# Dropping the products of constants between the 16 tiles of the first ranking in a graph stack kernel

### Which function is being tuned?

```python
def _topk_pool(x, A, p):
    score = jnp.tanh(x @ p / jnp.linalg.norm(p))
    k = int(np.ceil(RATIO * x.shape[0]))        # 1024 of 2048 at the first level
    vals, perm = jax.lax.top_k(score, k)
    xn = x[perm] * vals[:, None]
    An = A[perm][:, perm]
    return (xn, An, perm)

x = _bn(jax.nn.relu(_gcn(x, adj, conv_w[0], conv_b[0])), bn_g[0], bn_b[0])
for i in range(1, DEPTH + 1):
    A2 = _augment(A)                            # (A + I)(A + I), diagonal zeroed
    x, A, perm = _topk_pool(x, A2, pool_w[i - 1])
    x = _bn(jax.nn.relu(_gcn(x, A, conv_w[i], conv_b[i])), bn_g[i], bn_b[i])
```

### Which lines change?

Ahead of the products of a tile of the first ranking, the three products of constants (tiles 0 to 7) or two (tiles 8 to 12) are no longer issued: 8 x 3 + 5 x 2 = 34. Those ahead of the ranking (20 ahead of the scores, 9 by `rank0`) and the 10 behind it, ahead of `perm`, stay, and so does all of the deeper levels, where `skip_product` issues real work.

```diff
                 ranks = aux(f"rank{l}")
                 for t in range(TL[l]):
                     if not nat_in_pooling(l, t) and TL[l] - t > 3:
-                        if l == 0:
-                            idle_product("perm0", 0, 3 if TL[l] - t > 8 else 2)
-                        else:
+                        if l:
                             skip_product(2)
                     if t in SUMMED_BY_ACT[l]:
                         pe.wait_ge(*at("masked", l, SUMMED_BY_ACT[l].index(t) + 1))
```

### Where does the old version spend its time?

How to read it: one execution, slowest core, us unless ns; L and a number is a source line. 1 busy time by engine, 2 the same in 40 slices (tenths; PEclk the granted TensorE clock), 3 DMA queues, 4 the chain that set the end, 5 groups by cost and what they waited for, 6 DMA issues and landing times.

```text
span 739.0 us, 9880 instructions
## 1 busy us (share of the span) xinstructions
PE 695.4 (94%) x3579; PEld 375.6 (51%) x3579; DVE 256.8 (35%) x689; ACT 215.4 (29%) x424; POOL 168.5 (23%) x156
## 2 busy tenths in 40 slices
PE   8999999999998999899999999987998889998998
PEld 4556554465544655444444446544554544444445
DVE  4766776043359633100000001160214135226601
ACT  3876633121117833101000002343023232112301
POOL 2999900000004417121100000013200370000000
PEclk9999999999999999999999997999999999999999
DMA  9556189999300862597445027829415595096601
GB/s 315 191 214 218 67 323 404 354 338 309 94 0 2 309 272 75 126 240 174 96 120 126 29 30 236 304 112 370 145 43 172 193 352 216 23 409 246 241 0 58
DMA packets 83910, 139.38 MB, mean 189 GB/s; under 512 B 37928, under 2 KB 63424, under 8 KB 80288
## 3 DMA queue, kind: packets, MB, share of 16 engines
q1 hardware_dynamic: 75936, 107.53, 43.8%
q0 software_dynamic: 7936, 31.34, 11.7%
HBM read 101.34 MB, written 48.00 MB: 202 GB/s over the span
## 4 chain that ended last, share of the span: by engine, by line
PE 72%; DVE 10%; DMA 7%; ACT 7%; issue 2%; POOL 1%; SPq 0%; DVEq 0%; ACTq 0%; POOLq 0%
PE ps L1872 22%; PE ps L1566 14%; PE ps L1523 7%; PE ps L1755 4%; PE ps L1951 4%; PE ps L1456 4%; PE ps L1519 3%; PE ps L1686 2%; PE ps L1704 2%; DMA a_rows<-big 2%; PE ps L1552 2%; ACT mid L921 1%; PE ps L1463 1%; DMA big<-adj_unit,perm 1%; DMA features<-big 1%
## 5 line engine op out<-in xcount | busy, mean ns | idle before, releaser
L1872 PE MATMUL ps<-big 128*128 (+1 forms) x768 | 166.7, 379 | 4.5 <-DVE big L1358 2.5
L1566 PE MATMUL ps<-big,mid 128*128 128x512 f16 (+1 forms) x576 | 127.1, 379 | 2.1 <-DVE mid L1082 1.7
L1872 PEld LDWEIGHTS ps<-big 128*128 (+1 forms) x768 | 74.9, 98 | 94.2 <-issue 5.0
L779 ACT ACTIVATE mid<-ps 128x512 f32<-128x512 f32 (+2 forms) x49 | 27.7, 590 | 236.7 <-PE ps L1872 139.5
L1566 PEld LDWEIGHTS ps<-big,mid 128*128 128x128 f16 (+1 forms) x576 | 56.0, 98 | 68.7 <-issue 4.6
L1099 DVE SCALAR_TENSOR_TENSOR big<-ps,big 128x512 f16<-128x512 f32 x64 | 41.9, 686 | 22.8 <-ACT big L815 22.4
L1463 PE MATMUL ps<-ident,ones 128*128 128x512 f16 x183 | 45.9, 393 | 3.5 <-POOL plus_s L632 2.5
L1523 PE MATMUL ps<-mid 128*128 128x512 f32 x96 | 49.1, 594 | 0.0
L1481 PE MATMUL ps<-big 128*128 128x512 f16 x192 | 47.6, 393 | 0.0
L662 POOL TENSOR_TENSOR mid<-mid 128x2048 f32<-128x2048 f32 x10 | 45.3, 4526 | 0.0
L1755 PE MATMUL ps<-mid,big 128*128 128x512 f32 (+1 forms) x84 | 41.8, 601 | 2.2 <-ACT big L888 1.4
(11 more groups left out here) (217 smaller groups left out, 804.6 us busy)
## 6 DMA issues: line engine op xcount, KB each, us to landing
big<-adjT_part SPq DMA_DIRECT2D x16, 2048.0 KB, 15.0
adjT_part<-big SPq DMA_DIRECT2D x8, 2048.0 KB, 21.8
mid<-in_adj SPq DMA_DIRECT2D x12, 1024.0 KB, 5.0
res<-in_adj SPq DMA_DIRECT2D x4, 1024.0 KB, 4.9
a1T_rows<-mid SPq DMA_DIRECT2D x8, 512.0 KB, 2.7
a_rows<-big SPq DMA_DIRECT2D x8, 512.0 KB, 2.7
x_nat<-in_x SPq DMA_DIRECT2D x4, 256.0 KB, 7.8
features<-mid SPq DMA_DIRECT2D x1, 1024.0 KB, 26.4
```

The lines of the kernel that those rows point to most:

```text
L779: bk.read(nc.scalar.activation(dst, src, ACT.Copy, **kw), stage, i)
L1566: ins = T.matmul(ps[:, q, :], xx[:, k, :], atp[j][:, k, q * 512:(q + 1) * 512], start=start and n == 0, stop=stop and n == len(pairs) - 1, ...
L1872: ins = T.matmul(ps[:, bk.bank(f"sel0_{c}_{half}"), :], sel_b[c % 3][jb][:, k, :], sel_l[jl][:, k, half * 512:(half + 1) * 512], start=sta ...
```

### What were the times without the change?

| | before |
|---|---|
| median of 3 runs | 740.65 us |
| the profiled execution's own time | 740.75 us |
| its span | 739.0 us |
| mean granted TensorE clock | 0.986 of full speed |
| TensorE busy | 695.4 us (94%) |
| VectorE busy | 256.8 us (35%) |
| ScalarE busy | 215.4 us (29%) |
| GpSimd busy | 168.5 us (23%) |
| all L1463 (`idle_product`), whole kernel | 183 recorded, 45.9 us busy |

### What was predicted before the run?

The prediction took the ranking as not bound by TensorE, with VectorE and ScalarE busy 3.69 and 3.82 of 4 us. It summed 740.65 - 0.3 + 0.8 + 0.5 to about 741.6 us, range 739.4 to 745.2.

### Faster or slower?

The edit hardly moved the run time (+0.32%).

The changed kernel took 742.39 us (median of 20 runs, 740.41 to 746.78), the kernel before 740.16 us in the runs beside it (20 runs, 737.94 to 743.04). The ratio is 1.0032, 95% interval [1.0018, 1.0045]: 2.2 us slower at the medians. A second series, 12 runs of the change on one chip beside 23 of before, gave 1.0000 [0.9980, 1.0020]. Both are told of here, because the two don't say the same: their intervals meet only between 1.0018 and 1.0020.

A forecast was written before the change was run, and what follows sets the result against it.

The forecast's parts named there:

- TensorE doesn't bound the ranking: In the ranking: VectorE and ScalarE are busy 3.69 and 3.82 of 4 us, so at most 0.5 us comes back.
- 0.3 us of gain: In the ranking: the sum's credit of 0.3 us; VectorE waited for TensorE's one-column products only once, 0.5 us.
- The clock falls within the ranking: In the ranking's 14 us: without the dropped products TensorE's clock goes from 1.00 to 0.50.
- Perm 0.8 us late: Behind the ranking: 10 products take about 4.4 us, not 2.32; the 16 perm products end near 241.6, not 240.86 us.
- the way back: Clock's return from 0.50, seen elsewhere at about 460 us after some 5.5 us of wide work from 454.6 us.
- Another 0.5 us in the transposes behind at half clock: Behind perm: the transposes may run partly at half clock, adding 0.5 us.
- The strongest way to a loss: Clock 0.50 until about 250 us, transposes and kept products double, gathers' consumers late: about 746 us; over 0.5% slower 0.24.
- A late perm goes through to the end: Behind perm: the gathers start later by as much as perm, 0.8 us, counted in full in the total.
- its two over-sized terms: In the sum: 0.8 us for the late perm and 0.5 us for transposes partly at half clock.

### Why was the prediction right, and what it mis-sized?

The prediction was 741.6 us, within 0.5% of before; the first series of runs gave 742.39 us (ratio 1.0032 [1.0018, 1.0045]) and the second series 1.0000 [0.9980, 1.0020]. The change drops 34 products of constants between the tiles of the ranking. The main cause of the small effect is that they stood in TensorE's idle time and carried nothing but its clock, and that VectorE's one-hot matrices set the pace of perm: with the clock at half, the 10 products of constants behind the ranking took 4.43 us instead of 2.32, and perm was ready 20.71 and 21.06 us after VectorE's first comparison in two traces of the change, against 20.64 and 20.65 in two of before. That is 0.07 to 0.42 us of 740. The mechanism was forecast; that 741.6 us lies so near the 742.39 us of the first series is luck, since most of those 2.2 us come from nothing that the prediction or the traces name.

Point by point:

- TensorE doesn't bound the ranking, so nothing much comes back: right. The prediction counted 0.3 us of gain from one wait of 0.5 us for TensorE; none came, and the ranking took 16.21 us after and 16.19 before. VectorE and ScalarE went on as fast at half clock. The comparison that had seemed to wait 0.5 us for TensorE also needs ScalarE's sum of an earlier tile; that sum ended at 233.34 us and the comparison began at 233.42. After the change VectorE still stood idle for 0.51 us ahead of it.
- The clock falls within the ranking: right. In the first trace of the change it stood at 0.50 from 222.7 to 239.8 us, 17.1 us, and in the second for 13.7 us. The mean granted clock fell from 0.986 to 0.974 in the profiled executions. With the 34 products put back one column wide it was 0.50 all the same, so the width held it.
- Perm 0.8 us late: right in kind, too large. The step counted 4.4 us for the 10 products and 0.8 us for the 16 small ones that turn the one-hot matrices into perm. The 10 took 4.43 us in one trace of the change and 4.09 in the other, and 3.70 with narrow products between the tiles. The mis-sized term is the 16 behind them: in one row they took 0.55 to 0.59 us, since the clock was back by then or nearly so, and they began 0.2 us before the 10 had ended. The prediction took 5.5 us of wide work for the way back, from one place of the trace; it took 2.8 to 4.3 here.
- Another 0.5 us in the transposes behind at half clock: wrong. They took 1.95 us as before. They did take 3.65 us when the 10 products were left out too and nothing wide stood ahead of them; that kernel still measured 1.0001 of before.
- The strongest way to a loss, half clock until 250 us and some 6 us: it didn't come. Even with the 10 products behind the ranking left out as well the clock was back at 244.4 us, and the first transposes of gathered rows were 0.8 us late.
- A late perm goes through to the end: taken for granted, and borne out. With 20 products of constants behind the ranking instead of 10, perm was 1.85 us late, the first transposes of gathered rows started that much later, and the time was 1.0050 [1.0032, 1.0068] of before.

What the predicted sum had in 741.6 us is thus mostly its two over-sized terms; the traces bear out 0.1 to 0.4 us. The 2.2 us of the first series aren't explained by them. They may be scatter. The second series doesn't show them, two other kernels with half clock in the ranking measured 1.0000 (the 34 products put back one column wide) and 0.9993 (the same in one row ahead of the first tile), and the kernel before against itself gave 1.0010 with medians 1.5 us apart.

Three sources of scatter are seen: half clock at the start of the long run of 192 wide products behind the gathers, worth 1.7 us, which stood in one of two traces of before and in one of two of the change; TensorE's waits for gathered rows; and a wait for ScalarE of 1.3 us in one trace of before and 4.0 us in the other. More half clock elsewhere isn't the change's hidden cost. Over all executions the mean granted clock was 0.974 in the first series of the change and 0.975 in the second, beside 0.984 in the executions of before next to the second. That is an estimated 14 to 15 us more at half clock in a span of 739 us, and the ranking alone has 14 to 17. The difference between the two series is worth under 1 us at half clock, so under 0.5 us of time. Whether the shorter TensorE program costs something elsewhere stays open: with that row of 34 ahead of the first tile the median was 1.6 us below that of the change beside it, but the intervals overlap. By the two intervals the loss lies somewhere between nothing and 3.3 us.

On the scatter, the Trainium skill ("TensorE: Matmul & The Clock Gate", Part 1, What's actually happening) says that the monitor behind the clock runs free and doesn't restart with a kernel, so that the point of transition varies. The traces agree in that the point varies: the same ten wide products at the same place ended 3.70, 4.09 or 4.43 us after they began, and the same wait of 2.5 us was followed by half clock in one trace of the kernel before and not in another.

### What carries over to other kernels?

Products of constants that keep TensorE's clock up are worth what is waited for on TensorE behind them, not what they do to its clock: here 14 to 17 us of half clock cost 0.1 to 0.4 us, because VectorE set the pace up to perm and ten wide products that stayed had brought the clock back before the transposes. With these ten left out too, the transposes took 3.65 us instead of 1.95, and the first gathered rows were transposed 0.8 us later. Price such a change at the first place behind it where TensorE is what others wait for, and ask what that engine's work was paced by before. For an effect of a few tenths of a microsecond, compare the stretch in several traces and run the kernel before against itself; the total of one series of runs can be off by more than the effect.

### What did the runs show of the hardware?

- TensorE can be busy and lose its clock. In the kernel before, the row sums of 446.94 us are 32 products of one column in an unbroken row of 4.19 us, and the clock fell in their middle, at 449.8 us, and was 0.50 until 460 us. The 34 one-column products added to the ranking raised TensorE's busy time from 6.77 to 7.55 us of 16.19; the clock still fell, 5.4 us after the first comparison, and stayed at 0.50 to the ranking's end. With none it fell 3.5 and 6.2 us after it in two traces.
- At half clock a row of ten 512-column products takes 4.43 us and at full clock 2.32, 1.9 times; a one-column product and its weight load barely change (163 ns at full clock, median 165 ns in the trace after). Of the products measured here the one-column ones lose least at half clock.
- With the 34 products kept and the ten behind them left out, TensorE stood idle for 1.75 us from 235.8 us on; the clock fell at about 236.8 us, and the sixteen float32 transposes of 128 columns behind the gap took 3.65 us instead of 1.95.
